# Splitting Q and K of two heads on all 128 partitions, and laying out the parts by transfers

**Profiler page.** How to read it: one execution, slowest core, us unless ns; L and a number is a source line. 1 busy time by engine, 2 the same in 40 slices (tenths; PEclk the granted TensorE clock), 3 DMA queues, 4 the chain that set the end, 5 groups by cost and what they waited for, 6 DMA issues and landing times. The chain is left out here.

```text
span 695.4 us, 17363 instructions
## 1 busy us (share of the span) xinstructions
PE 563.9 (81%) x5898; PEld 457.4 (66%) x5899; DVE 468.3 (67%) x1376; ACT 330.9 (48%) x725; POOL 382.3 (55%) x387
## 2 busy tenths in 40 slices
PE   1797989898998989999999989898999726029890
PEld 1445777777786877778786868777778715029780
DVE  7685868686868787777868687877876475104562
ACT  1443636454646556564646465565644324015550
POOL 8005657474767676555667676755559540531344
PEclk9778999999999999999999999999999965559996
DMA  4423223141404050513324050505120040563530
GB/s 113 91 61 88 64 65 82 40 93 37 100 18 106 20 117 0 125 27 91 67 59 102 16 125 1 117 1 124 36 73 3 25 123 2 217 175 120 178 122 13
DMA packets 36275, 52.83 MB, mean 76 GB/s; under 512 B 4193, under 2 KB 24196, under 8 KB 36241
## 3 DMA queue, kind: packets, MB, share of 16 engines
q1 hardware_dynamic: 34704, 49.21, 27.6%
q0 software_dynamic: 1536, 3.19, 1.3%
HBM read 12.66 MB, written 6.90 MB: 28 GB/s over the span
## 5 line engine op out<-in xcount | busy, mean ns | idle before, releaser
L348 POOL TENSOR_TENSOR probs_lo<-probs 128x1024 f16<-128x1024 f32 (+2 forms) x250 | 279.2, 1148 | 5.3
L529 ACT ACTIVATE probs<-banks 128x512 f32<-128x512 f32 (+3 forms) x384 | 171.4, 489 | 124.7 <-PE banks L605 120.6
L591 PE MATMUL banks<-K,T 128*128 128x512 f32 (+3 forms) x384 | 148.0, 424 | 31.5 <-DMA K<-K 28.7
L343 POOL TENSOR_SCALAR_AFFINE_SELECT probs<-probs 128x512 f32<-128x512 f32 x64 | 41.0, 641 | 210.9 <-ACT probs L529 210.9
L413 DVE CUSTOM_DVE_ANT_0 junk<-banks,mask_rows 128x512 bf16<-128x512 f32 (+3 forms) x256 | 119.9, 487 | 44.8 <-PE banks L591 42.3
L603 PE MATMUL banks<-T,K 128*128 128x512 f32 (+3 forms) x384 | 138.7, 369 | 0.8 <-ACT probs L529 0.5
L605 PE MATMUL banks<-T,K 128*128 128x512 f32 (+3 forms) x384 | 128.7, 346 | 0.0
L591 PEld LDWEIGHTS banks<-K,T 128*128 128x128 f32 x384 | 70.7, 197 | 78.8 <-DMA K<-K 22.3
L620 PE MATMUL banks<-v_hi,probs 128*128 128x65 bf16 x1152 | 113.1, 195 | 5.6 <-DVE probs_lo L486 3.4
L620 PEld LDWEIGHTS banks<-v_hi,probs 128*128 128x128 bf16 x1152 | 104.9, 98 | 14.9 <-issue 11.9
L622 PE MATMUL banks<-v_lo,probs 128*128 128x64 f16 x1152 | 112.5, 194 | 0.0
(11 more groups left out here) (133 smaller groups left out, 731.0 us busy)
## 6 DMA issues: line engine op xcount, KB each, us to landing
T<-q_lo SPq DMA_DIRECT2D x32, 256.0 KB, 3.8
T<-T SPq DMA_DIRECT2D x32, 256.0 KB, 4.9
K<-K SPq DMA_DIRECT2D x32, 256.0 KB, 4.4
w_now<-weights SPq DMA_DIRECT2D x24, 322.0 KB, 2.6
xs_rows<-blank SPq DMA_DIRECT2D x8, 390.0 KB, 2.8
W<-in_L_attn_W_qkv_dram SPq DMA_DIRECT2D x16, 192.0 KB, 4.3
weights<-in_L_ffn_W_dram SPq DMA_DIRECT2D x8, 256.0 KB, 2.7
aux<-xs_rows SPq DMA_DIRECT2D x1, 1584.0 KB, 8.1
```

The source lines that it names most:

```text
L348: pool.tensor_tensor(probs_lo[:, s, part], probs[:, s, part], probs_hi[:, s, part], ALU.subtract).then_inc(s_plo, 1)
L529: act.activation(probs[:, s, OFF[j] + c:OFF[j] + c + w], ps_s[:, n % RING_S, 0:w], ACT.Exp, scale=SCALE).then_inc(s_exp, 1)
L591: pe.matmul(ps_m[:, n % RING_M, 0:w], T1[:, b, s, P * i:P * i + P], K1[:, b, s, c:c + w], start=True, stop=True).then_inc(full["M"], 1)
```

**Old kernel.**

| what | value |
|---|---|
| time, median of 3 runs | 697.16 us (693.39 to 697.69) |
| span of the profiled execution | 695.4 us, granted clock 0.917 of full speed on average |
| TensorE matmul busy | 563.9 us (81%) |
| TensorE weight load busy | 457.4 us (66%) |
| VectorE busy | 468.3 us (67%) |
| ScalarE busy | 330.9 us (48%) |
| GpSimd busy | 382.3 us (55%) |
| queue of the sync engine's transfers | 49.21 MB, 27.6% of the 16 DMA engines' time |

**Reference program.**

```python
qkv = layernorm(x) @ W_qkv
q, k, v = split(qkv)                       # 16 heads of 64
score = einsum('bihd,bjhd->bijh', q, k) / 8
w = softmax(causal(score), axis=2)
x = x + layernorm(einsum('bijh,bjhd->bihd', w, v) @ W_out)
h = relu(einsum('bsd,edf->besf', layernorm(x), W1) + b1)
y = einsum('besf,efd->besd', h, W2) + b2   # top-1 expert, times its gate
x = x + layernorm(y of the chosen expert)
```

**Patch.** Q and K of both heads are now rounded in one ScalarE instruction per piece on 128 partitions, into a tile `hi`, and the low part is one VectorE instruction into `lo`. All placing into `T` (which holds `T1` and `T2` side by side), `K1` and `K2` is done by transfers: the high part of Q goes by one transfer per head to `T1` and `T2`, the high part of K by two per head, and the low parts by one each. The semaphores are kept per head. The load of W for a later unit moves from S0 to S9, and the expert weights W1 and b2 are loaded after the attention instead of during it.

```diff
@@ -190,11 +189,12 @@
 
             W = sbm("W", [P, 2, 3, P])
             wout = sbm("wout", [P, NPAIR * D])
-            T1 = sbm("T1", [P, 2, 2, L], F32R)
-            T2 = sbm("T2", [P, 2, 2, L], F32R)
+            T = sbm("T", [P, 2, 2, 2, L], F32R)
+            T1, T2 = T[:, :, :, 0, :], T[:, :, :, 1, :]
             K1 = sbm("K1", [P, 2, 2, L], F32R)
             K2 = sbm("K2", [P, 2, 2, L], F32R)
-            q_lo = sbm("q_lo", [P, L], F32R)
+            hi = sbm("hi", [P, 2, L], F32R)
+            lo = sbm("lo", [P, 2, L], F32R)
...
                 def stack_q(u, b):
 
+                    sp.wait_ge(s_hi, 4 * u + 2)
+                    for s in range(2):
+                        o0, o1 = OWN[s]
+                        sp.dma_start(T[o0:o1, b, s, :, :].bitcast(F32),
+                                     hi[o0:o1, 0, :].bitcast(F32).unsqueeze(1).to_broadcast([DH, 2, L])
+                                     ).then_inc(s_q_stacked[s], 16)
                     sp.wait_ge(freed["Q"], 4 * u + 2)
                     for s in range(2):
                         (o0, o1), (t0, t1) = OWN[s], OTHER[s]
-                        sp.dma_start(T1[t0:t1, b, s, :].bitcast(F32), q_lo[o0:o1, :].bitcast(F32)).then_inc(s_q_stacked, 16)
-                        sp.dma_start(T2[o0:o1, b, s, :].bitcast(F32), T1[o0:o1, b, s, :].bitcast(F32)).then_inc(s_q_stacked, 16)
+                        sp.dma_start(T1[t0:t1, b, s, :].bitcast(F32), lo[o0:o1, 0, :].bitcast(F32)
+                                     ).then_inc(s_q_stacked[s], 16)
 
                 def stack_k(u, b):
 
                     sp.wait_ge(s_hi, 4 * u + 4)
                     for s in range(2):
-                        (o0, o1), (t0, t1) = OWN[s], OTHER[s]
-                        sp.dma_start(K1[t0:t1, b, s, :].bitcast(F32), K1[o0:o1, b, s, :].bitcast(F32)).then_inc(s_k_stacked, 16)
+                        o0, o1 = OWN[s]
+                        for t0, t1 in (OWN[s], OTHER[s]):
+                            sp.dma_start(K1[t0:t1, b, s, :].bitcast(F32), hi[o0:o1, 1, :].bitcast(F32)
+                                         ).then_inc(s_k_stacked[s], 16)
+                    sp.wait_ge(freed["Q"], 4 * u + 4)
+                    for s in range(2):
+                        o0, o1 = OWN[s]
+                        sp.dma_start(K2[o0:o1, b, s, :].bitcast(F32), lo[o0:o1, 1, :].bitcast(F32)
+                                     ).then_inc(s_klo_stacked[s], 16)
...
+                sp.wait_ge(s_const, 9)
                 stack_q(0, 0)
                 stack_k(0, 0)
                 max_rows(0, 0, 0)
-                sp.wait_ge(s_const, 9)
-                sp.dma_start(weights[:, :, F + FT:], b2_d.partition_broadcast(P)).then_inc(s_weights, 16)
 
                 def body(p, name):
                     for r, kind, i in stages(name):
                         u1 = 2 * p + r // 2 + 1
                         b1 = (r // 2 + 1) % 2
-                        if r in (0, 2) and (kind, i) == ("S", 0) and name != "last":
+                        if r in (0, 2) and (kind, i) == ("S", 9) and name != "last":
 
                             b = r // 2
                             sp.wait_ge(full["V"], 4 * p + 2 * b + 2)
                             sp.dma_start(W[:, b], w_slice(p + 1)).then_inc(w_loaded[b], 16)
-                        if (r, kind, i) == (1, "S", 0):
-
-                            sp.dma_start(weights[:, bass.ds(p, 1), 0:F].rearrange("r e f -> r (e f)"),
-                                         w1_d[bass.ds(p, 1)].rearrange("e r f -> r (e f)")).then_inc(s_weights, 16)
...
                 def q_low(u, b, i, bank):
 
                     dve.wait_ge(s_hi, 4 * u + i + 1)
-                    c = 512 * (i % 2)
-                    for s in range(2):
-                        o0, o1 = OWN[s]
-                        hi = (T1 if i < 2 else K1)[o0:o1, b, s, c:c + 512].bitcast(F32)
-                        dst = q_lo[o0:o1, c:c + 512] if i < 2 else K2[o0:o1, b, s, c:c + 512]
-                        last = dve.tensor_tensor(dst, ps_r[o0:o1, bank, :], hi, ALU.subtract)
-                    last.then_inc(freed["Q"], 1)
+                    at = (slice(None), i // 2, slice(512 * (i % 2), 512 * (i % 2) + 512))
+                    dve.tensor_tensor(lo[at], ps_r[:, bank, :], hi[at].bitcast(F32), ALU.subtract
+                                      ).then_inc(freed["Q"], 1)
...
                         if kind == "Q":
-                            if i == 0:
-
-                                dve.wait_ge(s_q_stacked, 64 * u1)
+                            if i % 2 == 0:
+
+                                for s in range(2):
+                                    if i == 0:
+                                        dve.wait_ge(s_q_stacked[s], 32 * u1)
+                                    else:
+                                        dve.wait_ge(s_klo_stacked[s], 16 * u1)
                             q_low(u1, b1, i, bank)
...
                 def q_high(u, b, i, bank):
                     act.wait_ge(full["Q"], 4 * u + i + 1)
                     c = 512 * (i % 2)
-                    for s in range(2):
-                        o0, o1 = OWN[s]
-                        last = act.activation((T1 if i < 2 else K1)[o0:o1, b, s, c:c + 512], ps_r[o0:o1, bank, :],
-                                              ACT.Copy)
-                    last.then_inc(s_hi, 1)
+                    act.activation(hi[:, i // 2, c:c + 512], ps_r[:, bank, :], ACT.Copy).then_inc(s_hi, 1)
...
                         if kind == "Q":
+                            if i % 2 == 0:
+
+                                for s in range(2):
+                                    act.wait_ge((s_q_stacked if i == 0 else s_k_stacked)[s], 32 * u1)
                             q_high(u1, b1, i, bank)
...
                 def max_scores(g, u, b, s, n):
                     if n == 0:
-                        pe.wait_ge(s_q_stacked, 64 * u + 64)
-                        pe.wait_ge(s_k_stacked, 32 * u + 32)
+                        pe.wait_ge(s_q_stacked[s], 32 * u + 32)
+                        pe.wait_ge(s_k_stacked[s], 32 * u + 32)
...
-                def scores(g, b, s, n):
+                def scores(g, u, b, s, n):
                     if n == 0:
+                        pe.wait_ge(s_klo_stacked[s], 16 * u + 16)
                         pe.wait_ge(s_m_rows, 32 * g + 32)
...
+    weights = sb("weights", [P, NE, WW])
...
             sp.dma_start(b1_rows[:], b1_d.rearrange("e (f q) -> (e f) q", q=P)).then_inc(s_b1, 16)
+            sp.dma_start(weights[:, :, 0:F], w1_d.rearrange("e r f -> r e f")).then_inc(s_weights, 16)
+            sp.dma_start(weights[:, :, F + FT:], b2_d.partition_broadcast(P)).then_inc(s_weights, 16)
             sp.dma_start(w2[:], w2_d.rearrange("e (f q) d -> q e f d", q=P)).then_inc(s_w2, 16)
...
             sp.wait_ge(s_expert, 1)
-            sp.wait_ge(s_weights, 16 * NE + 16)
+            sp.wait_ge(s_weights, 32)
             sp.wait_ge(s_b1_placed, 1)
```

More of the change, by code:

```diff
@@ L162, in build @@
         s_hi = sem("s_hi")
-        s_q_stacked = sem("s_q_stacked")
-        s_k_stacked = sem("s_k_stacked")
+        s_q_stacked = [sem(f"s_q_stacked{s}") for s in range(2)]
+        s_k_stacked = [sem(f"s_k_stacked{s}") for s in range(2)]
+        s_klo_stacked = [sem(f"s_klo_stacked{s}") for s in range(2)]
         s_v1 = sem("s_v1")
@@ L181, in build @@
         blank = sb("blank", [P, RW])
-        weights = sb("weights", [P, NE, F + FT + D])
         s_blank = sem("s_blank")
-        s_weights = sem("s_weights")
         main = ExitStack()
@@ L685, in body @@
                                 pe.wait_ge(s_exp, NS * g + i - RING_S + 1)
-                            scores(g, (r // 2) % 2, r % 2, i)
+                            scores(g, 2 * p + r // 2, (r // 2) % 2, r % 2, i)
                         if kind == "M":
@@ L721, in build, with moe @@
         moe(nc, ctx, sb, sem, x_sb, xnT, y_acc, identf, stats, meanvar, vareps, std, rstd, banks, rw_d, rb_d,
-            weights, s_weights, b1_d, w2_d, out_d, xs_d, s_blank, SLOTS, NT, D, NE, F, FT)
-def moe(nc, ctx, sb, sem, x_sb, xnT, acc, identf, stats, meanvar, vareps, std, rstd, banks, rw_d, rb_d, weights,
-        s_weights, b1_d, w2_d, out_d, xs_d, s_blank, SLOTS, NT, D, NE, F, FT):
+            w1_d, b2_d, b1_d, w2_d, out_d, xs_d, s_blank, SLOTS, NT, D, NE, F, FT)
+def moe(nc, ctx, sb, sem, x_sb, xnT, acc, identf, stats, meanvar, vareps, std, rstd, banks, rw_d, rb_d, w1_d,
+        b2_d, b1_d, w2_d, out_d, xs_d, s_blank, SLOTS, NT, D, NE, F, FT):
     BODY = 4
@@ L794, in moe @@
     number = sb("number", [P, BODY], mybir.dt.uint32)
+    s_weights = sem("s_weights")
     s_small = sem("s_small")
```

**Outcome.** New time over old: 1.0164, so slower.

The changed kernel took 708.11 us, median of 4 runs (704.44 to 710.63), against 695.27 us of the kernel before on the same chip (693.35 to 697.69). The ratio is 1.0164 with a 95% interval of 1.0132 to 1.0197: slower by 1.6%.

The account below looks back on a forecast made before the run. The prediction took TensorE to set the pace in the attention loop, which fills most of the span. From 697 us it took 20 us (K wait) and 9 us (earlier bank), giving 668 us, range 652 to 690 us.

Parts of the forecast that it names:

- 20 us of the wait of TensorE for the K copies: Attention, next unit's first row-maximum matmul: 1.3 of the 1.8 us wait for K goes, about 20 us over 15 units.
- 9 us from the PSUM bank that comes free earlier: Attention, TensorE's weight load: bank free about 1.3 us earlier per piece, 0.6 of 0.9 us wait goes, 9 us.
- The step that failed: Attention transfers: 3 MB instead of 1.5 MB per unit should fit, since DMA engines were busy 27.6% of the span.
- The relief for K: Attention, K copies: weight load out of the way, Q's high part starts earlier, first matmul waits for one head; 20 us.
- The mechanism of the shorter instructions: Attention, Q and K splitting: two ScalarE passes (592 ns) and two VectorE (687 ns) become one each, at about 691 ns.
- The later load of the expert weights: Expert weights loaded after the attention: lies under the router's work and costs about nothing.
- The way named for slower: Attention: doubled transfers queue ahead of K, landing it 2 us later every unit, about 727 us; slower by over 1%: 0.11.

**Why the prediction was wrong: the added copies fill the transfer queue ahead of K.**

The forecast was 668 us, faster by 4%, from two gains: 20 us of the wait of TensorE for the K copies, and 9 us from the PSUM bank that comes free earlier. Measured were 708.11 us, slower by 1.6%.

**The main cause.** The change doubles the bytes that are placed by transfers (1.5 MB to 3 MB per unit). The K copies that TensorE waits for now stand behind 1.5 MB of Q instead of 1 MB, since Q's high part goes into both `T1` and `T2` by transfer, and the rows of maxima, which the scores wait for, stand behind the low part of K. The copy into `T2` (called the second copy below) was ahead of K before too, but it is only needed a stage later. With all 3 MB kept, and only that second copy and the low part of K issued behind K and behind the rows of maxima, the kernel took 648.32 us instead of 708.11 (the reordered kernel below). The wait for K fell from 41.8 to 4.2 us and that for the maxima, 10.7 us before the reordering, to 0.2 us.

**The step that failed** is the sentence that the DMA engines were busy for 27.6% of the span, so that the volume should fit, and the estimate on it that 1.3 of the 1.8 us of the K wait would go. The average was of no use. In the stretch behind the Q copies the DMA engines were already full before the change: a share of 1.01 from 184 to 191 us. After it they were full from 184 to 199 us. What is ahead of K in that stretch counts at 214 GB/s: 0.5 MB (0.52 million bytes) more is 2.4 us. The trace before the change already had the full stretch. The wait grew from 28.7 to 41.8 us instead of shrinking by 20. Taking 0.5 MB away from ahead of K gives the same price: between the kernel with the low part of K alone moved and the reordered one, the wait fell from 40.9 to 4.2 us, 2.4 us per unit over 15 units.

**The relief for K did not come, because the full queue took it away.** The forecast took the weight load out of the place ahead of K as a gain. Before, ScalarE finished the last high part of K at 185.11 us and the copies were issued at 187.17; after, it finished at 186.45 and they were issued at 188.39. The delay of 2 us stayed. Where the weight load had been, the two issues of Q's low part now last 4.43 us, and with the second copy of Q moved away the same two last 1.75 us, and K is issued at 194.32 us when ScalarE finished it at 194.30. So an issue behind a full line takes longer. The reordered kernel has 1 MB of Q ahead of K, as before the change, and its wait for K is 4.2 us instead of 28.7: a relief of the size forecast came once half a megabyte was moved out of the way. The move of the weight load by itself was not tried.

**A wait that the forecast did not have** is that for the rows of maxima: ready at 192.84 us, issued at 195.21 us, behind the low part of K, which is only needed with them, in the scores. With the low part of K alone moved behind them the kernel took 694.53 us, 13.6 us less, which is the level of the kernel before (ratio 0.9974, interval 0.9951 to 0.9997).

**The mechanism of the shorter instructions was right, and its size too low.** Each instruction kept its time at double the partitions (599 and 690 ns against 592 and 687), and TensorE hardly waits for the low part any more. Forecast 9 us; measured 14.5 us, as the difference between the two kernels when both copy only half of the columns (670.96 before the change, 656.43 after it). The forecast let 0.6 of the 0.9 us per unit go; in these two kernels the wait of the weight load for the low part went nearly whole, from 16.5 to 2.6 us.

**The later load of the expert weights cost about nothing**, as forecast: 132.8 us from the router's load to the end before, 133.4 us after.

**The way named for slower** was the right one: the doubled transfers queue ahead of K. It was given too little weight, and its 727 us left out that the saved instructions give something back even then.

The sum closes by units. The distance between the Q copies of one unit and the next, averaged over the ten from the sixth on, read from the starts of the copies in each run's timeline:

| kernel | copied per unit | us per unit | time, us |
|---|---|---|---|
| before | 1.5 MB | 31.7 | 695.27 |
| before, half the columns copied | 0.75 MB | 30.0 | 670.96 |
| after | 3 MB | 32.6 | 708.11 |
| after, low part of K behind the maxima | 3 MB | 31.6 | 694.53 |
| after, half the columns copied | 1.5 MB | 28.9 | 656.43 |
| after, second copy of Q and low part of K behind K and the maxima | 3 MB | 28.9 | 648.32 |

Per unit the instructions gave 1.1 us (30.0 to 28.9), while the price of waiting for transfers rose from 1.7 us (31.7 less 30.0) to 3.7 us (32.6 less 28.9). The difference, 0.9 us, over 15 units is about the 13 us that were lost. That the reordered kernel and the one with half the columns have the same 28.9 us, with no wait for K in these units, says that nothing of the transfers that can be seen is left on the path in either; the 8 us between their times are from the first three units, where the latter still copies all columns and waits 14.0 us for K.

The rival, that ten issues in order and the round trip of K's own half through a transfer are the cost, doesn't stand: the reordered kernel has twelve issues and the same round trip and is the fastest.

On the queue the Trainium skill, page "DMA: Bandwidth & Descriptors", section "Queues, rings and completion order", says that each DMA engine works off the descriptors of a ring in the ring's order. The traces agree: what is issued ahead of K is paid by K, and moving 1 MB behind K and the maxima gave 59.8 us.

The page "Perfetto Trace Analysis" of the Trainium skill, section "DMA Instruction — HWDGE (DVE, Sync)", says that the time shown for an issue doesn't hold the movement of the data. This case agrees: a K copy's issue lasts about 0.9 us (3.68 us for four), and it lands after 5.7 us (median).

**What to carry to other kernels.**

The share of the DMA engines over the span says nothing of the stretch in which a transfer is waited for: look there at windows of a microsecond, and if the share is 1, count the bytes that are issued ahead of the transfer and price them at the rate of that stretch. A change that trades instructions for transfers pays if the copies are issued in the order in which they are needed; here the same 3 MB cost 59.8 us in one order and nothing that can be seen in another. Work saved on engines that do not set the pace still gave 14.5 us, since it frees the banks sooner for the engine that does.

**What was not expected of the hardware.**

The copies of Q and K, each of them over 64 partitions, ran at 214 to 231 GB/s with the share of all 16 DMA engines at 1.01, in stretches of 7 to 15 us. The loads of the expert weights in the changed kernel, over all 128 partitions, ran at about 400 GB/s with the engines as full (the last three numbers are granted clock, DMA share and GB/s):

```profile
580.00:584.00 4.00, 0.00 (x0) 0.00 (x0) 3.67 (x15) 0.36 (x2) 3.92 (x4) 0.50 1.05 401
```

So full DMA engines are not one rate, and these copies had little more than half of what the wide loads had. The loads also differ in coming from DRAM, and no run copies Q or K over 128 partitions at once, so that the width sets the rate is not shown. The Trainium skill, page "DMA: Bandwidth & Descriptors", section "Where 436 GB/s comes from", gives 435 GB/s as what the 16 ports carry together. The wide loads came near it; the copies over 64 partitions stayed at about half of it.

The issue of a transfer is no fixed cost: the two copies of Q's low part took 1.75 us to issue with 0.5 MB ahead of them and 4.43 us with 1 MB ahead of them, with the same size and shape.

TensorE's clock was not full in some units of the kernels that wait: in early ones before the change, and also in five of the ten units from the sixth on after it (0.95). The windows of the third to the sixth distance between Q copies, before:

```profile
80.85:114.55 33.70, 31.03 (x338) 25.33 (x338) 24.51 (x66) 17.70 (x37) 20.37 (x21) 0.95 0.27 67
114.55:148.35 33.80, 31.07 (x338) 25.51 (x338) 24.52 (x67) 17.76 (x37) 20.26 (x21) 0.95 0.26 62
148.35:182.65 34.30, 31.01 (x338) 25.41 (x338) 24.53 (x67) 17.48 (x36) 20.30 (x21) 0.95 0.27 65
182.65:214.35 31.70, 29.69 (x338) 23.89 (x338) 24.51 (x67) 17.79 (x38) 20.27 (x21) 1.00 0.28 65
```

And two windows of a unit's length in the same part of the reordered run:

```profile
79.20:108.10 28.90, 28.77 (x343) 24.04 (x340) 22.56 (x63) 15.33 (x33) 20.29 (x20) 1.00 0.58 132
108.10:136.90 28.80, 28.70 (x345) 24.11 (x342) 22.52 (x63) 15.41 (x33) 20.29 (x20) 1.00 0.54 119
```

A mean of 0.95 is a time at 2.4 GHz with a little at 1.2 GHz in it. The same work took 33.7 to 34.3 us at 0.95 and 31.7 us at 1.00, with TensorE busy for 31.0 us and 29.7 us. The kernel without the waits, whose TensorE is busy for all but 0.1 us of a unit, had the full clock in every unit from the third on. So part of what it gained over the kernel with the low part of K alone moved (46.2 us, of which 36.7 us are the wait for K, 40.9 less 4.2) may be the clock. An estimate: of the ten units from the sixth on, that kernel had seven at the full clock, 31.3 us each, and three at 0.95, 32.5 us each; the reordered one took 28.9 us. The 2.4 us per unit at the full clock are 36 us over 15 units, the wait for K; the other 10 us lie in the first units and in the three at the lower clock, and there waiting and clock were not separated.
